# Cosine attention rebuilt: one tile of 12 heads a turn, and the router reordered

**Trace summary.** The page is one execution under the profiler, slowest core; times in us unless marked ns, Lnnn a source line. Parts: engine busy times, 40 slices in busy tenths (PEclk is TensorE's granted clock), DMA queues, the critical chain, the costliest instruction groups (busy, mean ns, idle before and its releaser), DMA issues. The chain is left out here.

```text
span 1193.3 us, 27605 instructions
## 1 busy us (share of the span) xinstructions
PE 1093.8 (92%) x9820; PEld 893.4 (75%) x9820; DVE 790.0 (66%) x1791; ACT 601.8 (50%) x1129; POOL 479.8 (40%) x653
## 2 busy tenths in 40 slices
PE   6999999699996999967999997787899988999997
PEld 6988987578885888844555554664788877989987
DVE  4667766088885787755899896674488873544542
ACT  0332332188784556533666665663588863232231
POOL 3467556167774122222544443220477770020010
PEclk8999999599999999978999999799699998999999
DMA  9742422123321111101111111573133312222231
GB/s 251 200 132 92 137 87 80 40 61 103 92 85 54 40 53 53 40 27 28 41 27 40 29 32 48 185 238 110 41 97 95 100 55 66 69 77 57 55 81 41
DMA packets 107816, 96.57 MB, mean 81 GB/s; under 512 B 20934, under 2 KB 101385, under 8 KB 106698
## 3 DMA queue, kind: packets, MB, share of 16 engines
q1 hardware_dynamic: 101322, 89.02, 26.3%
q10 hardware_dynamic: 6400, 6.29, 1.5%
HBM read 54.26 MB, written 34.73 MB: 75 GB/s over the span
## 5 line engine op out<-in xcount | busy, mean ns | idle before, releaser
L1232 POOL TENSOR_TENSOR cos_probs<-cos_probs,cos_rtotal 128x384 f32<-128x384 f32 x64 | 53.4, 834 | 79.5 <-DVE cos_rtotal L1272 78.7
L227 PE MATMUL patch_ps_patch<-front_patch_w,patch_raw 128*128 128x192 f32 x384 | 67.5, 335 | 8.8 <-DMA patch_raw<-in_patches 8.8
L227 PEld LDWEIGHTS patch_ps_patch<-front_patch_w,patch_raw 128*128 128x128 f32 x384 | 65.0, 196 | 9.8 <-DMA patch_raw<-in_patches 6.7
L512 POOL TENSOR_TENSOR patch_hT_low<-patch_hT,patch_hT_high 128x512 fp32r<-128x512 f32 x48 | 65.5, 1385 | 14.5 <-DVE patch_hT_high L561 14.3
L227 PE MATMUL last_ps_f<-weights_fc,last_hT 128*128 128x192 f32 x384 | 67.0, 328 | 0.8 <-ACT last_hT L1974 0.8
L227 PEld LDWEIGHTS last_ps_f<-weights_fc,last_hT 128*128 128x128 f32 x384 | 62.2, 190 | 2.6 <-ACT last_hT L1974 1.7
L1974 ACT ACTIVATE last_hT<-last_ps_h,weights_ffn_shift 128x512 f32<-128x512 f32 x48 | 33.1, 690 | 57.7 <-PE last_ps_h L267 57.7
L227 PE MATMUL cos_ps_x<-weights_cos_qkv,weights_part_xT 97*128 97x384 f32 (+1 forms) x128 | 50.6, 544 | 9.0 <-DMA weights_part_xT<-by_token 9.0
L872 POOL TENSOR_TENSOR ffn_probs<-ffn_probs,ffn_rtotal 128x768 f32<-128x768 f32 x32 | 47.1, 1473 | 27.8 <-DVE ffn_rtotal L930 27.6
L872 POOL TENSOR_TENSOR tok_probs<-tok_probs,tok_rtotal 128x768 f32<-128x768 f32 x32 | 47.1, 1473 | 26.6 <-DVE tok_rtotal L930 26.6
L482 ACT ACTIVATE patch_hT<-patch_ps_h,weights_ff_b 128x512 f32<-128x512 f32 x48 | 33.1, 690 | 48.6 <-PE patch_ps_h L267 42.6
(11 more groups left out here) (296 smaller groups left out, 3351.2 us busy)
## 6 DMA issues: line engine op xcount, KB each, us to landing
patch_raw<-in_patches SPq DMA_DIRECT2D x8, 1536.0 KB, 7.8
scratch_y<-patch_yT ACTq DMA_DIRECT2D x16, 384.0 KB, 8.2
weights_part_xs<-scratch_y SPq DMA_DIRECT2D x16, 384.0 KB, 3.6
scratch_zn<-router_znT SPq DMA_DIRECT2D x16, 384.0 KB, 3.4
weights_part_xs<-scratch_zn SPq DMA_DIRECT2D x16, 384.0 KB, 3.5
ffn_res<-scratch_zb SPq DMA_DIRECT2D x16, 200.0 KB, 2.7
scratch_x<-patch_x SPq DMA_DIRECT2D x8, 384.0 KB, 3.0
tok_res<-scratch_x SPq DMA_DIRECT2D x16, 192.0 KB, 2.7
```

The lines of the kernel that those rows point to most:

```text
L227: last = pe.matmul(out, a, b, start=(n == 0), stop=(n == len(lhs) - 1))
L512: pool.tensor_tensor(hT_low[:, k, :], hT[:, k % HRING, :], hT_high[:, k, :].bitcast(F32), ALU.subtract).then_inc(h_low, 1)
L1232: pool.tensor_tensor(probs[:, ring, :, :], probs[:, ring, :, :], rtotal[:, ring % 2, :].unsqueeze(2).to_broadcast([P, HH, SEQ]), ALU.mult) ...
```

**Old kernel.**

| what | value |
|---|---|
| time, median of 3 | 1194.05 us (1193.59 to 1195.37) |
| profiled execution: its own time, its span | 1195.11 us, 1193.3 us |
| busy share of the span: PE, DVE, ACT, POOL | 92%, 66%, 50%, 40% |
| first and last start of a scores matmul in the cosine phase | 552.8 us, 728.8 us |
| 670 to 680 us of the cosine phase: PE, DVE, ACT, POOL busy | 9.74, 9.34, 6.81, 5.51 us |
| 790 to 800 us of the router phase: PE, DVE, ACT, POOL busy | 8.83, 7.09, 6.87, 2.13 us |
| first and last start of a router output projection | 738.3 us, 806.2 us |

**Task.**

```python
def _L0_attn_ref(x, in_proj_weight, in_proj_bias, logit_scale, head_scale, out_w, out_b):
    ...
    qkv = x @ in_proj_weight.T + in_proj_bias          # 64 images x 64 tokens, 192 features
    q, k, v = jnp.split(qkv, 3, axis=-1)               # 12 heads of 16
    attn = jnp.einsum('nhld,nhmd->nhlm', _normalize(q), _normalize(k))
    attn = attn * jnp.exp(jnp.minimum(logit_scale, LOGIT_SCALE_MAX))[None]
    attn = jax.nn.softmax(attn, axis=-1)
    o = jnp.einsum('nhlm,nhmd->nhld', attn, v) * head_scale[None]
    ...
    return o @ out_w.T + out_b
# router
e = _gelu(_ln(x, r_ln_g, r_ln_b) @ r_in_w.T + r_in_b)
g = jnp.mean(e[:, RESERVE:, :], axis=1, keepdims=True)
h1 = _gelu(jnp.concatenate([e, jnp.broadcast_to(g, e.shape)], axis=-1) @ r_o1_w.T + r_o1_b)
h2 = _gelu(h1 @ r_o2_w.T + r_o2_b)
logits = (h2 @ r_o3_w.T + r_o3_b).reshape(B, N, BS, 2)
```

**Modification.** In the cosine phase a turn is now one tile with all 12 heads. The scores are 12 matmuls of 32 rows (two heads), into three banks. Row sums come out of the mix, from columns of ones beside the values, and the output is divided after the mix and transposed. The root is one power on GpSimd, which also takes the product of q and k with their scale, and the key mask as a product instead of DMAs. The normalised inputs are read from the by-token buffer directly. The loops are written out. In the router the transposes and their copies come earlier in the turn, on two buffers; the routing of a batch and three loads for the next phase come later.

```diff
 def cos_phase(nc, w, big):
+    L_N, L_Q, L_K, L_S, L_EXP, L_T, L_PV, L_O, L_V = 1, 2, 3, 4, 5, 6, 7, 8, 5
+    TURNS = NT + L_O + 1
...
+        ps_s = mem.ps("ps_s", (P, PAIRS, 512))
+        ps_t = mem.ps("ps_t", (P, 2, 512))
+        ps_x = mem.ps("ps_x")
+        ps_k = mem.ps("ps_k")
         ps_o = mem.ps("ps_o")
...
+                def project_qk(i, n):
+                    wait(pe, squared, n)
+                    wait(pe, qk_copied, n)
+                    wait(pe, v_ready, 2 * done_by(i, L_V))
+                    layer(pe, ps_x[:, 0:2 * DIM], [big[0:HALF, 0, columns(n)], big[0:HALF + 1, 1, columns(n)]],
...
+                def scores(n):
+                    pe.wait_ge(masked, n + 1)
+                    pe.wait_ge(qkt_ready, n + 1)
+                    wait(pe, shift_done, n)
+                    for c in range(2):
+                        for a in range(2):
+                            for b in range(PAIRS):
+                                rows = span(b, 2 * HD)
+                                last = pe.matmul(ps_s[span(a, SEQ), b, span(c, P)], qkT[rows, n % 2, c, span(a, SEQ)],
+                                                 kmask[rows, n % 2, c, :, span(a, SEQ)], start=True, stop=True)
...
+                def mix(n):
+                    pe.wait_ge(pt_ready, n + 1)
+                    pe.wait_ge(v_ready, 2 * (n + 1))
+                    wait(pe, o_done, n)
+                    for c in range(2):
+                        for b in range(PAIRS):
+                            pair = PAIRS * c + b
+                            for a in range(2):
+                                last = pe.matmul(ps_o[span(a, SEQ), pair * (SUMS + 2):(pair + 1) * (SUMS + 2)],
+                                                 probsT[:, n % 2, c, b, span(a, SEQ)], vblk[:, n % VRING, a, pair, :],
+                                                 start=True, stop=True)
...
+                def turn_o(i, n):
+                    for c in range(2):
+                        last = pe.transpose(ps_k[0:HALF, span(c, P)], o[:, n % 2, span(c, HALF)], w["ident"][:, :])
...
+                for i in range(TURNS):   # TensorE: turn_qk, scores, mix, project_values, transposes, turn_o, project_qk
+                # ScalarE: square, copy of qk, copy of qkT, exponential, two copies of values, copy of probsT, copy to big
...
+                    n = tile(i, L_Q)     # GpSimd
+                    if n is not None:
+                        pool.wait_ge(scaled, n + 1)
+                        pool.wait_ge(qk_copied, n + 1)
+                        wait(pool, qkt_mm, n - 1)
+                        pool.tensor_tensor(qkn[:, n % 2, :].rearrange("p (h d) -> p h d", d=HD),
...
+                        pool.tensor_tensor(kmask[:, n % 2, :, :, :], qkT[:, n % 2, 2:4, :].unsqueeze(2).to_broadcast([HALF, 2, 2, P]),
...
+                        pool.wait_ge(floored, n + 1)
+                        wait(pool, scaled, n - 1)
+                        pool.tensor_tensor(rnorm[:, n % 2, :], floor2[:, n % 2, :], minus_half[:, :], ALU.pow).then_inc(rooted, 1)
...
+                        dve.tensor_reduce(rowmax[:, :, :], rows, AX, ALU.max).then_inc(maxed, 1)
...
+                        dve.tensor_tensor(shifted[:, n % 2, :, :, :], rows, rowmax[:, :, :].unsqueeze(3).to_broadcast([P, PAIRS, 4, SEQ]),
+                                          ALU.subtract).then_inc(shift_done, 1)
...
+                        dve.reciprocal(rtotal[:, :, :], pairs[:, :, SUMS:SUMS + 2]).then_inc(inverted, 1)
...
 def router_phase
-        znT = mem.sb("znT", [P, 3, GROUP], F32R)
+        znT = mem.sb("znT", [P, 2, 3, GROUP], F32R)
...
+                    g = at(i, L_TURN)    # moved from the end of the turn, TensorE
+                    if g is not None:
+                        pe.wait_ge(zn_ready, g + 1)
+                        wait(pe, znt_ready, 2 * g)
+                        for c in range(2):
+                            for t in range(TILES):
+                                last = pe.transpose(ps_t[c][:, span(t, P)], zn[:, t, feature_cols(c)], w["ident"][:, :])
+                            last.then_inc(turned, 1)
                     g = at(i, L_LOGITS)
...
+                    if i == GROUPS + L_TURN:
+                        dve.wait_ge(l_copied, BATCH)
+                        route_batch(0)
+
+                dve.wait_ge(l_copied, GROUPS)
+                route_batch(1)
```

More of the change, by code:

```diff
@@ L969, in cos_phase @@
         rnorm = mem.sb("rnorm", [P, 2, 2 * HEADS])
[L970 to L977, removed]
+        minus_half = mem.sb("minus_half", [P, 2 * HEADS])
         qk_scale = mem.sb("qk_scale", [P, 2, 2 * HEADS])
@@ L1023, in run @@
[L1023 to L1033, removed]
@@ L1035, in cos_phase @@
-        with nc.Block() as block:
[L1037 to L1063, removed]
+        qkT = mem.sb("qkT", [HALF, 2, 4, P])
@@ L1065, in _, with tile, done_by, columns @@
+        def tile(i, lag):
+            return i - lag if 0 <= i - lag < NT else None
+        def done_by(i, lag):
+            return min(max(i - lag + 1, 0), NT)
+        def columns(n):
+            return slice(n * P, (n + 1) * P)
+        with nc.Block() as block:
             @block.tensor
             def _(pe):
-                pe.wait_ge(*loaded)
[L1069 to L1082, removed]
@@ L1145, in _, with project_values @@
-                run(pe, step)
+                def project_qk(i, n):
[3 more added lines that the diff above has]
+                    layer(pe, ps_x[:, 0:2 * DIM], [big[0:HALF, 0, columns(n)], big[0:HALF + 1, 1, columns(n)]],
+                          [qkv_w[0:HALF, 0, 0:2 * DIM], qkv_w[0:HALF + 1, 1, 0:2 * DIM]]).then_inc(qk_mm, 1)
+                def project_values(i, n):
+                    wait(pe, squared, done_by(i, L_N))
+                    wait(pe, qk_copied, done_by(i, L_N))
+                    for a in range(2):
+                        for c in range(2):
+                            rows = HALF + c
+                            for odd in range(2):
+                                c0 = 2 * DIM + odd * HALF
+                                last = pe.matmul(ps_x[span(odd, SEQ), span(a, HALF)], big[0:rows, c, n * P + a * SEQ:n * P + (a + 1) * SEQ],
+                                                 qkv_w[0:rows, c, c0:c0 + HALF], start=(c == 0), stop=(c == 1))
+                    last.then_inc(v_mm, 1)
@@ new lines, in turn_qk @@
+                def turn_qk(i, n):
+                    pe.wait_ge(qkn_ready, n + 1)
+                    wait(pe, ot_ready, done_by(i - 1, L_O))
+                    wait(pe, qkt_ready, n)
+                    for m in range(4):
+                        last = pe.transpose(ps_k[0:HALF, span(m, P)], qkn[:, n % 2, span(m, HALF)], w["ident"][:, :])
+                    last.then_inc(qkt_mm, 1)
+                def scores(n):
[8 more added lines that the diff above has]
+                                                 kmask[rows, n % 2, c, :, span(a, SEQ)], start=True, stop=True)
+                    last.then_inc(scored, 1)
@@ new lines, in transposes @@
+                def transposes(n):
+                    pe.wait_ge(exped, n + 1)
+                    wait(pe, pt_ready, n)
+                    for c in range(2):
+                        for b in range(PAIRS):
+                            last = pe.transpose(ps_t[:, c, span(b, P)],
+                                                probs[:, n % 3, b, 2 * c:2 * c + 2, :].rearrange("p h k -> p (h k)"), w["ident"][:, :])
+                    last.then_inc(turned, 1)
[4 more added lines that the diff above has]
+                    for c in range(2):
+                        for b in range(PAIRS):
+                            pair = PAIRS * c + b
+                            for a in range(2):
+                                last = pe.matmul(ps_o[span(a, SEQ), pair * (SUMS + 2):(pair + 1) * (SUMS + 2)],
+                                                 probsT[:, n % 2, c, b, span(a, SEQ)], vblk[:, n % VRING, a, pair, :],
+                                                 start=True, stop=True)
+                    last.then_inc(mixed, 1)
@@ new lines, in turn_o @@
+                def turn_o(i, n):
+                    pe.wait_ge(o_done, n + 1)
+                    wait(pe, qkt_ready, done_by(i, L_K))
+                    wait(pe, ot_ready, n)
+                    for c in range(2):
+                        last = pe.transpose(ps_k[0:HALF, span(c, P)], o[:, n % 2, span(c, HALF)], w["ident"][:, :])
+                    last.then_inc(ot_mm, 1)
+                pe.wait_ge(*loaded)
+                for i in range(TURNS):
+                    if tile(i, L_K) is not None:
+                        turn_qk(i, tile(i, L_K))
+                    if tile(i, L_S) is not None:
+                        scores(tile(i, L_S))
+                    if tile(i, L_PV) is not None:
+                        mix(tile(i, L_PV))
+                    if tile(i, L_V) is not None:
+                        project_values(i, tile(i, L_V))
```

(171 more changed lines are left out.)

279 lines of the change are left out of this document (44 added, 235 removed).

**Estimate beforehand.** TensorE was taken to bound the cosine phase: a period near 5.05 us instead of about 5.6, 0.55 us less times 32 tiles, gives 18 us, the router perhaps 2 us; forecast 1174 us, 8 times in 10 between 1154 and 1206 us.

**Outcome.** Change in run time: +1.3%.

The changed kernel takes 1213.52 us (median of 4, 1209.33 to 1214.4) against 1194.22 us of the kernel before beside it: ratio 1.0133, 95% interval 1.011 to 1.0156. It is slower by about 19 us.

A forecast was written before the change was run, and what follows sets the result against it.

The forecast's parts named there:

- two cases for the power: GpSimd, cosine phase, 24 columns: cost growing with columns, about 5 us, or mostly fixed, 2 to 2.5 us and below the period.
- the strongest way to the other side: Power growing with columns: GpSimd needs 7 us a tile with product and key mask, kernel near 1240 us; slower overall 0.28.
- TensorE's sum: Cosine phase: TensorE saves 0.86 us a tile, of which a period near 5.05 us, 0.55 us less, was expected.
- The scores: TensorE, cosine phase: from 1.7 us a tile to the 0.68 us of the other attention phase.
- the mix: TensorE, cosine phase: 0.85 us a tile before, estimated 0.75 us with 64 columns of weights loaded instead of 32.
- the two transposes of the output: TensorE, cosine phase: two transposes come in, adding 0.26 us a tile.
- the wait of some 0.3 us for a copy of values in a shared bank: TensorE's last job of a turn waits for ScalarE's fifth job, a value copy, behind about 3.5 us of ScalarE's work.
- matmuls that wait for nothing: Kernel before, 90 us of the cosine phase: TensorE bounds it, its matmuls never wait, a tile takes about 5.6 us.
- Filling and draining: Cosine phase: filling and draining nine one-tile turns costs about what it did.
- The router: Router phase: its transposes, moved forward onto a doubled buffer, give perhaps 2 us.

**Why the prediction was wrong.**

**The outcome.** 1174 us was forecast, faster, between 1154 and 1206 us; measured was 1213.52 us, slower by 1.3%. The main cause is the power on GpSimd: on 24 columns it takes 4.16 us a tile, and it lies on both paths that set the tile's period of 6.42 us (about 5.6 us before). With the power on 4 of the 24 columns, a constant in the other 20 and all other work kept, the kernel took 1163.14 us, 2.9% under the kernel before. TensorE's granted clock is not the cause: with VectorE's list reordered it was 1.00 from 560 to 720 us (0.94 in the changed kernel), and a tile still took 6.25 us.

**The step that failed.** The prediction gave two cases for the power: a cost that grows with the columns (about 5 us, 7 us a tile, 1240 us), or a mostly fixed one (2 to 2.5 us, hidden under TensorE). It took the second as likelier and left the power out of the period; that is the step that failed. Nothing in its rows chose between the two: every power in the trace of before had 4 columns. Measured were 1.007 us at 4 columns, 2.27 us at 12 and 4.16 us at 24, so 0.158 us a column and 0.38 us fixed. Of the 1.007 us at 4 columns 0.63 us was per column, so most of the 1.015 us in the page before was not fixed. A cost per column was the mechanism named as the strongest way to the other side; it was off in size (4.16 us, not 5; 6.25 to 6.42 us a tile, not 7) and wrongly ranked.

**What it also missed.** The prediction added up engines. The changed kernel also has a path across two of them: VectorE's scale (the inverse norms times the gain) waits for the power at the end of its turn and holds up the row maximum, and behind it the sum of squares and the floor (their lower bound) that the next power needs. It is a small part of this loss: with VectorE's list reordered, so that the scale takes the power of the turn before, a tile took 6.25 us instead of 6.42. Moving the product of q and k from GpSimd to the head of VectorE's turn, which an engine sum calls a gain, lengthened that path and gave 1242.58 us. Reordering VectorE's list alone gave 1207.75 us; reordering it and putting the product behind the scale gave 1172.18 us, with all roots taken.

**TensorE's sum came out close, in part by luck.** A period near 5.05 us was forecast for the case in which GpSimd does not bind; with the power on 4 columns it was 4.96 us. The scores took 0.68 us, as read from the other attention phase. But the mix took 0.89 us where 0.75 us was estimated, and the two transposes of the output 0.38 us where 0.26 us was, while the wait of some 0.3 us for a copy of values in a shared bank did not show: with the power on 4 columns TensorE was busy for the whole of 560 to 680 us. Two terms too small and one too large nearly cancelled. The sum also started from matmuls that wait for nothing; they waited 1.1 us in 90 us for such a copy.

**Filling and draining** were said to cost what they did. The first scores came 11.3 us earlier and the drain, from the last scores to the router's first projection, took 6.3 us longer: 5 us net in favour of the change, a small miss. Why the drain grew was not tested.

**The router** was given 2 us. From its first projection to the end of the span the kernels took 455.0 us before and 454.8 us after; with the old router behind the new cosine phase the kernel took 1218.38 us (ratio 1.0167 against 1.0133). The two intervals overlap, so an effect of the router's order of some 0.3% in favour of the change stays open; it is no part of the loss.

**What to carry to other kernels.**

An operation seen at one size only has no price at another. Where the forecast hangs on it, weigh both ways of scaling. It helps to set such an instruction beside a plain one: in the kernel before, the power on 4 columns took 1.0 us where GpSimd's plain products on 48 columns took under 0.3 us. That left 0.7 us to explain, as a fixed cost or as work per column; one run with the power at another width settles which.

Count a period as the longest closed path, not only as the busiest engine. An in-order engine that waits for another at the end of its turn puts the first operations of its next turn behind that wait. The product of q and k with their scale, moved from GpSimd to VectorE, made the changed kernel 2.3% slower with VectorE's list as it was, and with that list reordered the two edits together made it 3.4% faster.

**What the runs showed of the hardware.**

Some VectorE operations wait for GpSimd's, and the wait shows only as a longer duration. In the changed kernel the floor of 24 columns took 0.59 us while the key mask ran on GpSimd; in the kernels where it ran clear of the key mask it took 0.18 us. With VectorE's list reordered and the product of q and k on VectorE, the scale of 24 columns took 1.01 us beside the key mask, against 0.18 us in the changed kernel, and ended just after it (644.03 + 1.03 and 644.09 + 1.01). In the changed kernel the sum of squares, with one input from SBUF, kept its 0.54 us beside the key mask. The Trainium skill, "SBUF — State Buffer", section "SBUF: two separate sides", says that the two engines share a port pair that one instruction holds exclusively, against VectorE operations in a two-port mode or with two inputs in SBUF. The key mask rows agree with that rule.

The power differs. In the kernel with VectorE's list reordered and the product on VectorE, while the power ran (639.90 to 644.05), VectorE's product of two SBUF inputs ran from 640.01 in 0.56 us, its usual time, and the floor from 643.46 in 0.18 us. The same section of "SBUF — State Buffer" in the Trainium skill has the pair held for the whole instruction; these rows show a GpSimd instruction of 4.15 us during which VectorE was not held up, and the measurement decides. Why the power does not hold it is open.
